# Mixer side work reordered at the change of group, with the skip product on GpSimd

## The edit

Four things are moved, all in the mixer:

- the skip product goes from ScalarE to GpSimd, and its weights are laid out so that one contiguous load per half of the partitions brings them;
- on the queue of SyncE the next weight item goes ahead of the loads of the next group and of output weights 6 and 7; on ScalarE and GpSimd gate item 2 goes ahead of the other work at the start of the chunks, and on ScalarE output weights 4 and 5 come behind it;
- VectorE makes `ul` of a chunk in the next chunk, behind the scaling of the part from the state, instead of at the end of its own chunk (the last chunk stays), and the low parts of output weights 6 and 7 come behind the first square tree of the second chunk;
- the output product waits for the output weights tile by tile.

```diff
@@ SyncE
-                    sp.dma_start(skip[n * HP:(n + 1) * HP, g % 2, :],
-                                 dr["skip"][g].rearrange("(t s) -> s t", s=2)[n].unsqueeze(0)
-                                 .broadcast_to([HP, GT]), allow_slow_non_contiguous=True).then_inc(skip_in[g % 2], 16)
+                    sp.dma_start(skip[n * HP:(n + 1) * HP, g % 2, 0:GH - n],
+                                 dr["skip"][g, n:GH].unsqueeze(0).broadcast_to([HP, GH - n])).then_inc(skip_in[g % 2], 16)
...
-                    if q % B == 0 and c == 0:
-                        out_weights(q // B, 6)
-                        out_weights(q // B, 7)
-                    if c == 1 and q + 1 < Q:
-                        small_of(q + 1)
-                        if q % B == B - 1:
-                            group_of(q // B + 1)
                     if c < last_chunk:
                         item(gate_item(q + 1, 2 * c + 4))
+                        if c == 1 and q + 1 < Q:
+                            if q % B == B - 1:
+                                group_of(q // B + 1)
+                            small_of(q + 1)
+                        if q % B == 0 and c == 0:
+                            out_weights(q // B, 6)
+                            out_weights(q // B, 7)
@@ TensorE, finish
-                pe.wait_ge(wo_low, GT * (q // B + 1))
                 if n:
                     pe.wait_ge(acc_s, n)
                 for t in range(GT):
+                    if c == 0 and q % B == 0:
+                        pe.wait_ge(wo_low, GT * (q // B) + t + 1)
@@ ScalarE
-                    if 4 <= n < CT:
-                        skip_of(q, n - 4)
                     if q % B == 0 and 6 <= n < CT:
                         out_high(q // B, n - 6)
-                if q % B == 0:
-                    out_high(q // B, 4)
-                    out_high(q // B, 5)
                 for c in range(BT_):
                     if c == 0:
                         gate_out(q + 1, 0)
-                        skip_of(q, GT - 2)
-                        skip_of(q, GT - 1)
+                        high_part(gate_item(q + 1, 2))
+                    if c == 0 and q % B == 0:
+                        out_high(q // B, 4)
+                        out_high(q // B, 5)
                     clipped(q + (c + 1) // BT_, (c + 1) % BT_)
-                    high_part(gate_item(q + 1, 2 * c + 2))
+                    if c:
+                        high_part(gate_item(q + 1, 2 * c + 2))
@@ GpSimd
+            def skip_of(q, j):
+                m = j + 2
+                pool.wait_ge(hs_turned, hs_s * q + m)
+                pool.tensor_scalar(uT[:, j, :], uT[:, j, :], skip[:, q // B % 2, 2 * j:2 * j + 1], None, ALU.mult).then_inc(skipped, 1)
...
                     low_part(own_item(q, n + 2))
...
+                    if n == 3:
+                        pool.wait_ge(skip_in[q // B % 2], 32 * (q // B // 2) + 32)
+                    if n >= 4:
+                        skip_of(q, n - 4)
+                low_part(gate_item(q + 1, 2))
                 pool.wait_ge(small_in[q % 2], 64 * (q // 2) + 64)
                 decayed(q, 0)
+                skip_of(q, GT - 2)
+                skip_of(q, GT - 1)
                 for c in range(BT_):
...
-                    low_part(gate_item(q + 1, 2 * c + 2))
+                    if c:
+                        low_part(gate_item(q + 1, 2 * c + 2))
@@ VectorE
+            def rest(q, c):
+                dve.wait_ge(u_high, BT_ * q + c + 1)
+                dve.tensor_tensor(ul[:, :, :], uT[:, :, chunk(c)], plain(uh[:, :, :]), ALU.subtract).then_inc(u_low, 1)
...
                     if c:
+                        rest(q, c - 1)
                         square_tree(q, c - 1)
+                        if q % B == 0 and c == 1:
+                            out_low(q // B, 6)
+                            out_low(q // B, 7)
...
-                    if q % B == 0 and c == 0:
-                        out_low(q // B, 6)
-                        out_low(q // B, 7)
                     if c:
                         add(q, c - 1)
-                    dve.wait_ge(u_high, n + 1)
-                    dve.tensor_tensor(ul[:, :, :], uT[:, :, cs], plain(uh[:, :, :]), ALU.subtract).then_inc(u_low, 1)
+                    if c == last_chunk:
+                        rest(q, c)
```

More of the change, by code:

```diff
@@ L461, in mamba_block @@
         cw = sb("cw", [P, CT, TAPS + 1])
-        skip = sb("skip", [P, 2, GT])
+        skip = sb("skip", [P, 2, GH])
         hs = sb("hs", [P, BT_, GC])
@@ L752, in high_part @@
                 act.activation(wh[:, it % 2, :], ring[:, it % RING, :], ACT.Copy).then_inc(w_high, 1)
[L754 to L759, removed]
             def clipped(q, c):
@@ L797, in _ @@
                 act.wait_ge(cw_in, 32 * (q // B + 1))
-                act.wait_ge(skip_in[q // B % 2], 32 * (q // B // 2) + 32)
                 for n in range(CT + 1):
```

## What the kernel has to compute

```python
proj = einsum('bsd,ed->bse', x, in_proj_w)        # gate, hs|B|C, dt
xc = conv1d(hBC, conv_w, depthwise, 4 taps) + conv_b
hs, Bm, Cm = split(silu(xc))
# per chunk of 128 tokens: diagonal part, running state, part from the state before
Y = (Y_diag + Y_off) + hs * D[None, None, :, None]   # D: the skip weights, one per head
g = Y * silu(gate)
g = g * rsqrt(mean(g*g over the group) + EPS)
out = (g * norm_w) @ out_proj_w.T
```

## Baseline

| | |
|---|---|
| median time of three runs | 2943.86 us (2940.36 to 2944.8) |
| profiled execution: time, span | 2940.8 us, 2939.1 us |
| mean granted TensorE clock | 0.954 of full speed |
| TensorE busy | 2610.5 us, 89% |
| VectorE busy | 2091.2 us, 71% |
| ScalarE busy | 1738.0 us, 59% |
| GpSimd busy | 849.2 us, 29% |
| DMA queue of the core, share of 16 engines | 27.2% |

### Profiler output for the unedited kernel

One profiled execution on the slowest core, in us unless ns is written; L12 is line 12 of the kernel. 1 busy time (PEld: TensorE's weight loads), 2 busy tenths in 40 slices (PEclk: granted clock), 3 DMA queues, 4 the chain that ended last, 5 costly groups with the idle time before them and its releaser, 6 DMA issues. The chain is left out here.

```text
span 2939.1 us, 38419 instructions
## 1 busy us (share of the span) xinstructions
PE 2610.5 (89%) x13604; PEld 2092.3 (71%) x13604; DVE 2091.2 (71%) x3099; ACT 1738.0 (59%) x3419; POOL 849.2 (29%) x574
## 2 busy tenths in 40 slices
PE   3599999999999899999999996499879999999984
PEld 1477777777777777777787775388658888888863
DVE  2187687778777777777777776444378888889866
ACT  3387586676676767767766763898343434433333
POOL 1244343334344344344333432200230111110002
PEclk8799999999999999999999998699989999999996
DMA  1442443342433434334334321433010000000001
GB/s 50 130 128 87 114 126 99 110 133 83 122 124 93 130 102 107 115 106 117 109 102 124 109 84 47 125 116 87 22 41 37 37 37 36 37 37 1 19 0 47
DMA packets 176893, 244.61 MB, mean 83 GB/s; under 512 B 54968, under 2 KB 122688, under 8 KB 166336
## 3 DMA queue, kind: packets, MB, share of 16 engines
q1 hardware_dynamic: 176704, 242.15, 27.2%
HBM read 236.86 MB, written 5.25 MB: 82 GB/s over the span
## 5 line engine op out<-in xcount | busy, mean ns | idle before, releaser
L866 POOL TENSOR_TENSOR in_wl<-ring,in_wh 128x512 fp32r<-128x512 f32 x288 | 402.7, 1401 | 816.8 <-ACT in_wh L752 816.8
L112 PE MATMUL mb<-xh,in_wh 128*128 128x512 f32 x1152 | 485.0, 421 | 94.9 <-POOL in_wl L866 94.9
L916 DVE SCALAR_TENSOR_TENSOR tmp<-mb,cw,tmp 128x511 f32<-128x511 f32 (+2 forms) x480 | 357.5, 748 | 191.4 <-ACT tmp L806 179.4
L114 PE MATMUL mb<-xh,in_wl 128*128 128x512 f32 x1152 | 466.1, 405 | 0.0
L113 PE MATMUL mb<-xl,in_wh 128*128 128x512 f32 x1152 | 463.9, 403 | 0.0
L112 PEld LDWEIGHTS mb<-xh,in_wh 128*128 128x128 f32 x1152 | 223.2, 194 | 162.3 <-ACT sgT L743 64.7
L769 ACT ACTIVATE mix<-mix,msmall 128x128 f32<-128x128 f32 x1024 | 307.3, 393 | 16.4 <-DMA mix<-decay_rows 16.4
L1653 ACT ACTIVATE sc<-sc,nb 128x256 f32<-128x256 f32 (+1 forms) x256 | 120.8, 474 | 243.9 <-DVE nb L1532 243.9
L114 PEld LDWEIGHTS mb<-xh,in_wl 128*128 128x128 f32 x1152 | 223.0, 194 | 54.9
L806 ACT ACTIVATE tmp<-mb,cw 128x512 f32<-128x512 f32 x160 | 124.9, 780 | 230.4 <-PE mb L114 230.4
L113 PEld LDWEIGHTS mb<-xl,in_wh 128*128 128x128 f32 x1152 | 224.0, 194 | 44.6
(11 more groups left out here) (206 smaller groups left out, 6114.7 us busy)
## 6 DMA issues: line engine op xcount, KB each, us to landing
ring<-in_w_in SPq DMA_DIRECT2D x288, 256.0 KB, 4.1
mix<-decay_rows SPq DMA_DIRECT2D x64, 1024.0 KB, 5.5
tmp<-exp_rows SPq DMA_DIRECT2D x96, 256.0 KB, 4.1
wraw<-in_w_out SPq DMA_DIRECT2D x64, 256.0 KB, 4.4
q<-in_codes SPq DMA_DIRECT2D x14, 768.0 KB, 6.5
am<-in_scales SPq DMA_DIRECT2D x28, 384.0 KB, 5.0
wqkv<-in_w_qkv SPq DMA_DIRECT2D x8, 1280.0 KB, 6.2
wo<-in_w_o SPq DMA_DIRECT2D x8, 1024.0 KB, 4.8
```

The lines of the kernel that those rows point to most:

```text
L112: pe.matmul(out, lh, rh, start=start, stop=False)
L114: return pe.matmul(out, ll, rh, start=False, stop=stop)
L866: pool.tensor_tensor(wl[:, it % 2, :], ring[:, it % RING, :], plain(wh[:, it % 2, :]), ALU.subtract).then_inc(w_low, 1)
L916: ins = dve.scalar_tensor_tensor(out=tmp[:, n % TMP, a:], in0=step_bank[n % 4][:, 0:512 - a], scalar=cw[:, n, TAPS - 1 - a:TAPS - a], in1= ...
```

## Measured

Faster: a run takes 3.1% less time than it did.

| | before | after |
|---|---|---|
| median time | 2944.21 us (four runs, with those made beside the changed kernel) | 2851.36 us (2850.13 to 2854.64) |
| ratio | 1 | 0.9689, 95% interval 0.9672 to 0.9706 |
| mean granted TensorE clock | 0.954 | 0.964 |
| TensorE busy | 2610.5 us | 2581.2 us |
| ScalarE busy | 1738.0 us | 1660.9 us |

TensorE does the same 13604 matmuls in 29.3 us less busy time. Of the 89.0 us between the two profiled spans (2939.1 and 2850.1 us) that leaves 59.7 us of idle time.

A forecast was written before the change was run, and what follows sets the result against it. TensorE was taken as nearly full, with only about 90 us of mixer waits to win. Terms of 14, 24 and 17 us sum to 55 us, of which 31 us were kept: 2913 us, range 2885 to 2943.

The forecast's parts named there:

- gate item 2 behind other work: At each group's first step TensorE waits 3.73 us for gate item 2; 3 us won in 8 groups, 24 us.
- `ul` ahead of the scaling: On VectorE `ul` no longer precedes the scaling of the part from the state; half of 34.0 us won, 17 us.
- ScalarE's wait for the ring of weights at a change of group: Next group's loads precede a ring item on SyncE's queue, ScalarE sits 9.45 us; TensorE wins 2 us at 7 changes, 14 us.
- what can be won, and how much of it: In the mixer only TensorE's waits, about 90 us, can be won and the matmuls stay; three places sum to 55 us.
- The discount: Removed waits partly return later on the chain of ScalarE and VectorE, so of 55 us a little over half, 31 us, stays.
- strongest case against the change: GpSimd's skip product takes about 2.3 us, overruns its idle by 0.5 us, costs 48 us: 2961 us; slower 0.09.

## Review

### Why the prediction was too small

**The main cause.** TensorE was held up by two suppliers at the start of a group's chunks: ScalarE and GpSimd, late with the weights of the next step's third gate tile (gate item 2), and VectorE, late with the scaling of the part from the state. The change made both early at once, and the 93 us are 59.7 us less idle time of TensorE and 29.3 us less busy time for the same matmuls (the profiled spans differ by 89.0 us). Removing one hold-up alone is worth little. With gate item 2 first, and nothing else changed, the kernel took 2948.5 us against 2939.0 us beside it (ratio 1.0026, 1.0013 to 1.004): 42.4 us of waits for low parts of weights went, and 47.2 us came for the scaling, as the low part of the gated result (`ul`) and two output weights stood ahead of it on VectorE. With `ul` moved into the next chunk, and nothing else, it took 2914.7 us (0.9913), and the waits for low parts stayed at 72.1 us. Together with the rest of the change they give 0.9689. Taken back alone from the changed kernel, the first costs 42 us and the second 61 us, though each of these runs has waits of over 2 us in more steps than the kernel before had. The two sums, 9 us lost and 24 us won one way, 103 us the other, can't come from terms that add up.

**What the prediction had right.** It named three places: gate item 2 behind other work, `ul` ahead of the scaling, and ScalarE's wait for the ring of weights at a change of group. All three stood in the trace, and the direction was right. For the third the cause was another. The prediction blamed the order on SyncE's queue, but with the old order put back into the changed kernel ScalarE waited only 9.4 us for the ring, against 74.4 us before, and the time rose by 6 us by the medians, 12 us by the ratios. The traces point to the strided form of the skip load, which the change replaced by a contiguous one: from issue to landing it took 10.8 us before (median) and 3.5 us with the old order put back. That the form is the cause was argued and not shown, as it was never changed alone.

**The step that failed: what can be won, and how much of it.** The prediction said that only TensorE's waits can be won, while the matmuls stay, and it counted 55 us of them: 14 us at seven changes of group, 24 us at eight first steps, and half of the 34.0 us for the scaling, for which it gave no reason. Measured, 86.9 us of these waits went, and 29.3 us of busy time besides. At the changes of group 20.1 us had stood, at the first steps 33.2 us, and of the waits for the scaling 25.6 us went; 6.1 us at the mixer's start and 7.7 us of short waits for low parts were not counted at all.

**The discount was right in size by luck.** The prediction took 24 of its 55 us off, as removed waits partly come back as later ones on the chain of ScalarE's clipping and exponent and VectorE's mask product. 24.5 us of new waits did come, but elsewhere: 17.9 us for the state, from GpSimd's skip product, and 6.6 us for the square tree. For the scaling, which hangs on the mask product, the waits fell. With gate item 2 alone moved, far more came back, 47.2 us for 42.4. What stood between the mask product and the scaling there was 4.25 us in a first step (3.04 us for two output weights, 1.21 us for `ul`), and the whole change takes all of it away. The move of the two output weights was described but never priced.

**A term was missing: the clock.** Every count in the prediction was of idle time, with the matmuls taken as constant. After a wait of 4.56 us the granted clock stood at 0.56 for the next 6 us and the matmuls started 0.43 us apart instead of 0.23. Over seven groups the busy time of the same matmuls fell by 20.4 us beside 51.1 us of idle time, while the granted clock went from 0.98 to 1.00. So each 1 us of idle time saved brought another 0.4 us on average here (20.4 / 51.1). The Trainium skill's page "TensorE: Matmul & The Clock Gate" (section "What's actually happening") says that the clock has two states, 1.2 and 2.4 GHz, set by how busy the array has been; the two spacings of matmuls in this trace, a factor of 1.9 apart, agree.

**GpSimd's new work was rightly held harmless.** The prediction's strongest case against the change was a skip product of about 2.3 us there. It took 1.57 us (median), within the 1.8 us of room that was worked out, and after the first 150 us TensorE never waited for low parts of weights. But it was no gain either: with the product back on ScalarE the time was 2847.9 us, the same within the intervals (0.9694 and 0.9689). So in the changed kernel ScalarE's 91 us of skip products would not be on TensorE's path; whether they were in the kernel before was not tried. On GpSimd they hold up VectorE's first add of each step, 63.3 us in 16 waits, from which TensorE's new waits for the state come: those fell from 19.3 to 1.4 us with the product back. The Trainium skill's page "Perfetto Trace Analysis" (section "Optimizing Scalar/DVE Operations") warns that moving operations between GpSimd and VectorE might not help, as the two share a read port of the on-chip memory. This product came from ScalarE, and what the trace shows against the move is the wait for the product; but the two engines do block each other in these traces, as the last section shows.

What stays open: what the contiguous skip load is worth in time, and what the place of output weights 6 and 7 and the output product's wait tile by tile are worth; none of them was run alone. The two moves of the main cause were not run together without the rest either.

### What to carry to other kernels

When the fullest engine is fed by two chains, write down for each what it would wait for next once the first wait is gone, and price the moves of a change together: alone one here was worth nothing and the other 24 us, and with the rest of the change they were worth 93 us. Before taking a discount for waits that come back, look at the queue of the engine that would cause them, and at what the change itself puts there. When a wait seems to come from the order on a queue, check how long the transfers ahead take to land: here putting the old order back brought 9.4 of 74.4 us of ScalarE's waits back, and the form of one small load is the likelier cause of the rest. And where TensorE is 90% busy, a wait of 4 us can cost more than its length: behind one of 4.56 us the granted clock was 0.56 for 6 us.

### What the runs showed of the hardware

Some operations of VectorE with two inputs from on-chip memory don't run side by side with GpSimd's here. The 128x1024 subtraction for `ul` takes 1.22 us by itself. When it starts while GpSimd works, it takes about as much longer as the two overlap: its length less the overlap is 1.07 to 1.09 us nearly every time (14 of 14 cases over 2 us in the kernel before, 21 of 22 with `ul` back at the end of its own chunk). The state multiplication of GpSimd, in the second chunk of a second step of the kernel before, and VectorE's `ul` behind its start:

```profile
284.87 2.94 POOL L898 TENSOR_TENSOR state<-state,msmall 128x1024 f32<-128x1024 f32 x1 [0.97 <-PE mb L706]
```
```profile
285.97 2.92 DVE L1057 TENSOR_TENSOR m_ul<-uT,m_uh 128x1024 fp32r<-128x1024 f32 x1
288.81 1.28 DVE L1015 TENSOR_TENSOR tmp<-mb,tmp 128x512 f32<-128x512 f32 x2
```

So ahead of the scaling `ul` cost up to 2.92 us and not 1.22 us, which is part of why its place mattered so much; behind the scaling, in the changed kernel, it never took over 1.88 us. In the changed kernel the 128x1024 add of the part from the state took 2.32 us while GpSimd made a low part:

```profile
382.74 1.40 POOL L856 TENSOR_TENSOR in_wl<-ring,in_wh 128x512 fp32r<-128x512 f32 x1 [3.55 <-ACT in_wh L752]
382.89 2.32 DVE L1036 TENSOR_TENSOR uT<-uT,tmp 128x1024 f32<-128x1024 f32 x1
```

In the next chunk, at 397.68 us, with GpSimd idle, it is back at 1.22 us. Where VectorE starts first, GpSimd is the one that takes longer: in the changed kernel its state multiplication took 1.90 us where it started first, and 3.40 us where it began during VectorE's mask product, which kept its 2.28 us. A multiplication of 128x512 by one value per partition took 1.57 us on GpSimd and 0.71 us on ScalarE.
